# A graph layer whose edge tiles hold 126 edges instead of 128, in chunks of eight tiles instead of four

**Profiler page.** One profiled execution on the slowest core, in us unless ns is written; L12 is line 12 of the kernel. 1 busy time (PEld: TensorE's weight loads), 2 busy tenths in 40 slices (PEclk: granted clock), 3 DMA queues, 4 the chain that ended last, 5 costly groups with the idle time before them and its releaser, 6 DMA issues.

```text
span 3944.1 us, 42448 instructions
## 1 busy us (share of the span) xinstructions
PE 2450.8 (62%) x13796; PEld 2106.9 (53%) x13796; DVE 1421.1 (36%) x1983; ACT 537.5 (14%) x629; POOL 2958.0 (75%) x3133
## 2 busy tenths in 40 slices
PE   6699665555665565556556556655655555666666
PEld 4577555555555555555555555555545555555555
DVE  6437333333333333333333333333333333344433
ACT  6222111110111111101111111111111101111111
POOL 7777777777777777777777777777777777777775
PEclk9569555555555555555555555555555655566555
DMA  8223222222222222222222222222222222333322
GB/s 232 75 77 119 77 86 77 78 78 86 78 77 86 78 78 78 85 78 78 86 77 78 81 83 78 77 86 78 77 83 80 78 77 86 98 108 110 109 82 67
DMA packets 188109, 343.14 MB, mean 87 GB/s; under 512 B 73911, under 2 KB 74999, under 8 KB 187483
## 3 DMA queue, kind: packets, MB, share of 16 engines
q0 software_dynamic: 100000, 205.00, 17.8%
q1 hardware_dynamic: 79457, 121.83, 9.9%
q10 hardware_dynamic: 8406, 13.14, 1.0%
HBM read 326.93 MB, written 12.81 MB: 86 GB/s over the span
## 4 chain that ended last, share of the span: by engine, by line
POOL 73%; issue 24%; DMA 1%; SPq 1%; DVE 0%; ACT 0%; PE 0%; ACTq 0%; POOLq 0%; DVEq 0%
POOL x_all L388 37%; POOL rows L388 36%; DMA table<-rows 0%; ACT h_space L680 0%; SPq L312 0%; SPq L314 0%; DMA b_upd_col<-in_b_upd 0%; DVEq L1022 0%; ACTq L680 0%; DVE space L819 0%; DVE rows L858 0%; POOLq L399 0%; DVE update L1028 0%; POOLq L297 0%; DMA rows<-table,index 0%
## 5 line engine op out<-in xcount | busy, mean ns | idle before, releaser
L388 POOL DMA_INDIRECT x_all<-table,index x1536 | 1451.4, 945 | 467.9 <-issue 467.9
L388 POOL DMA_INDIRECT rows<-table,index x1517 | 1437.3, 947 | 470.2 <-issue 461.9
L465 PE MATMUL pre<-w_attr_sb,attrs 64*128 64x128 f32 x6250 | 798.7, 418 | 1378.5 <-DVE x_all L949 697.5
L465 PEld LDWEIGHTS pre<-w_attr_sb,attrs 64*128 64x128 f32 x6250 | 671.2, 305 | 1457.4 <-DVE x_all L949 715.5
L512 PEld LDWEIGHTS seg<-space,rows 128*128 128x128 f32 x3178 | 582.3, 280 | 60.7 <-issue 49.0
L512 PEld LDWEIGHTS seg<-space,x_all 128*128 128x128 f32 x3072 | 570.5, 283 | 58.5 <-issue 51.9
L512 PE MATMUL seg<-space,rows 128*128 128x64 f32 x3178 | 596.1, 367 | 2.3 <-ACT rows L718 2.3
L949 DVE TENSOR_TENSOR x_all<-pre,x_all 128x1024 f32<-128x1024 f32 x192 | 234.6, 1224 | 973.9 <-DMA x_all<-table,index 973.9
L512 PE MATMUL seg<-space,x_all 128*128 128x64 f32 x3072 | 584.2, 370 | 0.0
L949 DVE TENSOR_TENSOR rows<-pre,rows 128x1024 f32<-128x1024 f32 (+1 forms) x190 | 231.6, 1221 | 875.7 <-DMA rows<-table,index 875.4
L718 ACT ACTIVATE rows<-rows 128x1024 f32<-128x1024 f32 x199 | 210.0, 1055 | 1654.1 <-DVE rows L949 1540.6
(11 more groups left out here) (78 smaller groups left out, 576.5 us busy)
## 6 DMA issues: line engine op xcount, KB each, us to landing
attrs<-in_attr SPq DMA_DIRECT2D x130, 768.0 KB
x_all<-table,index POOLq DMA_INDIRECT x1536, 2.5
rows<-table,index POOLq DMA_INDIRECT x1517, 2.5
table<-rows SPq DMA_DIRECT2D x25, 224.0 KB
h_space<-in_x ACTq DMA_DIRECT2D x13, 224.0 KB
out<-h_space ACTq DMA_DIRECT2D x13, 224.0 KB
x_all<-in_x ACTq DMA_DIRECT2D x12, 224.0 KB
out<-x_all ACTq DMA_DIRECT2D x12, 224.0 KB
```

Source lines behind the costliest of these rows:

```text
L388: pool.indirect_dma_start(slot_rows(j)[:, t, :], None, source, bass.IndirectOffsetOnAxis(index[:, j, t:t + 1], 0))\
L465: return pe.matmul(columns(j, q, PAIR)[:, t * D:(t + 1) * D], attrs[half * K_ATTR:(half + 1) * K_ATTR, j % 2, q, e * P:(e + 1) * P], w_att ...
```

**Old kernel.**

| what | value |
|---|---|
| median of 3 runs | 3948.63 us (3947.44 to 3949.86) |
| profiled execution | 3945.82 us, span 3944.1 us |
| GpSimd (POOL) busy | 2958.0 us, 75% of the span |
| TensorE (PE) busy | 2450.8 us, 62% |
| VectorE (DVE) busy | 1421.1 us, 36% |
| ScalarE (ACT) busy | 537.5 us, 14% |
| granted TensorE clock, mean | 0.594 of full |
| DMA queue of the gathers | 100,000 packets, 205.00 MB, 17.8% of 16 engines' span |

**Task.**

```python
h = jnp.maximum(_layernorm(x, axis=-1), 0.0)          # x: (12500, 128)
# row = src, col = dst, both (400000,); edge_attr: (400000, 64)
m_in = jnp.concatenate([h[row], edge_attr], axis=1)
hid = jax.nn.relu(m_in @ msg_w1 + msg_b1)
messages = hid @ msg_w2 + msg_b2
aggregated = jax.ops.segment_sum(messages, col, num_segments=12500)
u = jax.nn.relu(jnp.concatenate([h, aggregated], axis=1) @ upd_w1 + upd_b1)
return x + u @ upd_w2 + upd_b2
```

**Change tried.** A tile holds 126 edges, so 400,000 edges make 3,175 tiles (3,125 before) and 132 full blocks and a last one of 7 tiles (130 and 5 before); every tile of edges takes partitions 0 to 125. A chunk is as long as a pair, eight tiles, and its window is 80 targets instead of 64, so a block has 3 chunks of 80 columns instead of 6 of 64. The number of nodes, the first stage and the gather call are otherwise as they were. A gather of 126 rows has 14 equal shares of 9 rows where one of 128 has 16 of 8.

```diff
 P = 128
+EDGES = 126
 UNROLL = 5
-TILES = 4
-PAIR = 2 * TILES
+PAIR = 8
 PAIRS = 3
 TILES_B = PAIRS * PAIR
-CHUNKS_B = 2 * PAIRS
 SLOTS = 8
 AHEAD = 5
-CHUNK = TILES * P
-WINDOW = 64
+WINDOW = 80
...
-            return rows[:, j] if j < SLOTS // 2 else rows_late[:, j - SLOTS // 2]
+            return rows[0:EDGES, j] if j < SLOTS // 2 else rows_late[0:EDGES, j - SLOTS // 2]
...
             def gather(source, j, tiles):
                 for t in range(tiles):
-                    pool.indirect_dma_start(slot_rows(j)[:, t, :], None, source, bass.IndirectOffsetOnAxis(index[:, j, t:t + 1], 0))\
+                    pool.indirect_dma_start(slot_rows(j)[:, t, :], None, source, bass.IndirectOffsetOnAxis(index[0:EDGES, j, t:t + 1], 0))\
                         .then_inc(gathered[j][t // PAIR], 16)
...
                 for t in range(tiles):
-                    c, e = q * 2 + t // TILES, t % TILES
-                    last = pe.matmul(seg[:, j % 2, c * WINDOW:(c + 1) * WINDOW], slot_rows(j)[:, q * PAIR + t, :],
-                                     mask[:, j % 2, c, e, :], start=(e == 0), stop=(e == TILES - 1 or t == tiles - 1))
+                    last = pe.matmul(seg[:, j % 2, q * WINDOW:(q + 1) * WINDOW], slot_rows(j)[:, q * PAIR + t, :],
+                                     mask[:, j % 2, q, t, :], start=(t == 0), stop=(t == tiles - 1))
...
                 dve.tensor_tensor(mask[:, j % 2].rearrange("p c t w -> p (c t) w")[:, 0:tiles, :],
-                                  iota[:, 0:WINDOW].unsqueeze(1).to_broadcast([P, tiles, WINDOW]),
-                                  dst_rel[:, bass.ds(b * TILES_B, tiles)].unsqueeze(2)
-                                  .to_broadcast([P, tiles, WINDOW]), ALU.is_equal).then_inc(masks_made, 1)
+                                  iota[0:EDGES, 0:WINDOW].unsqueeze(1).to_broadcast([EDGES, tiles, WINDOW]),
+                                  dst_rel[0:EDGES, bass.ds(b * TILES_B, tiles)].unsqueeze(2)
+                                  .to_broadcast([EDGES, tiles, WINDOW]), ALU.is_equal).then_inc(masks_made, 1)
```

More of the change, by code:

```diff
@@ L1 @@
+import itertools
 import math
@@ L26 @@
 ROWS = 4
-BASES = 8
+BASES = 4
 EPS = 1e-5
@@ L41, in gnn_layer @@
     BLOCKS = src.shape[0]
-    K_ATTR = attr_last.shape[0]
+    K_ATTR = w_attr.shape[0]
     TILES_LAST = src_last.shape[1]
@@ L45, in gnn_layer @@
     LAST = BLOCKS
-    CHUNKS = -(-ALL_TILES // TILES)
+    PAIRS_LAST = -(-TILES_LAST // PAIR)
+    CHUNKS = BLOCKS * PAIRS + PAIRS_LAST
+    COLUMNS = PAIR // 2 * EDGES
     NP = N // (ROWS * UNROLL * 5)
@@ L81, in gnn_layer @@
     REST = range(len(FINISH), GROUPS)
-    assert FINAL in FINISH.values() and len(REST) == 1
+    assert FINAL in FINISH.values() and len(REST) <= 2
     with ExitStack() as ctx:
@@ L149, in gnn_layer @@
                    x_all[0:NP, (J - ROWS) * D:J * D].rearrange("p (r d) -> p r d", r=ROWS)]
-        base_row = h_space[0:1, PAIR * P:PAIR * P + (BLOCKS + 1) * BASES].bitcast(I32)
-        h_t = attrs[:, :, :, :].rearrange("p s q e -> p (s q e)")[:, 0:UNROLL * ROWS * NP].rearrange("p (k e) -> p k e", k=UNROLL)
+        spot = 2 * ROWS * D
+        base_row = h_space[0:1, spot:spot + (BLOCKS + 1) * BASES].bitcast(I32)
+        spot += (BLOCKS + 1) * BASES
+        part = h_space[:, spot:spot + 2 * PAIRS * WINDOW].rearrange("p (s w) -> p s w", s=2)
+        part_wide = h_space[:, spot:spot + WIDE]
+        spot += 2 * PAIRS * WINDOW
+        mask_sum = h_space[0:EDGES, spot:spot + 2 * PAIRS * WINDOW].rearrange("p (s w) -> p s w", s=2)
+        assert PAIR * P <= 2 * ROWS * D and WIDE <= 2 * PAIRS * WINDOW
+        h_t = attrs[:, :, :].rearrange("p s e -> p (s e)")[:, 0:UNROLL * ROWS * NP].rearrange("p (k e) -> p k e", k=UNROLL)
         table_out = rows[0:NP, SLOTS // 2 - 1].rearrange("p t d -> p (t d)")[:, 0:UNROLL * ROWS * D]\
@@ L247, in gnn_layer, with last_one @@
                   (b_upd2_bc[:, :], b_upd2.to_broadcast([P, D]))]
+        def last_one(b):
+            return isinstance(b, int) and b == LAST
         def tiles_of(b, q):
-            return TILES_LAST if isinstance(b, int) and b == LAST else PAIR
-        def chunks_of(b):
-            return -(-TILES_LAST // TILES) if isinstance(b, int) and b == LAST else CHUNKS_B
+            return min(PAIR, TILES_LAST - q * PAIR) if last_one(b) else PAIR
         def pairs_of(b):
-            return 1 if isinstance(b, int) and b == LAST else PAIRS
+            return PAIRS_LAST if last_one(b) else PAIRS
         def pair_slot(j, q):
@@ L287, in exists @@
             b = block_of(i, j)
-            return not isinstance(b, int) or 0 <= b < LAST or (b == LAST and q == 0)
+            return not isinstance(b, int) or 0 <= b < LAST or (b == LAST and q < PAIRS_LAST)
         def rounds_of(i):
@@ L332, in _ @@
             store_table(0)
-            sp.dma_start(index[:, EARLY:SLOTS, :], src[EARLY:SLOTS].rearrange("b p t -> p b t")).then_inc(index_next_loaded, 16)
-            for p, q in ((0, DP // 16 * 16), (DP // 16 * 16, DP)):
-                sp.dma_start(dst_tiles[p:q], dst_rows[p:q]).then_inc(dst_loaded, 16)
+            sp.dma_start(index[0:EDGES, EARLY:SLOTS, :], src[EARLY:SLOTS].rearrange("b p t -> p b t")).then_inc(index_next_loaded, 16)
+            sp.dma_start(dst_tiles, dst_rows).then_inc(dst_loaded, 16)
             store_table(1)
@@ L458, in attr_loaded_for @@
             def attr_loaded_for(i, j):
-                last = exists(i, j) and isinstance(i, int) and block_of(i, j) == LAST
-                pe.wait_ge(attr_loaded[j % 2], (i * (SLOTS // 2) + j // 2) * 16 + (32 if last else 16))
+                pe.wait_ge(attr_loaded[j % 2], (i * (SLOTS // 2) + j // 2) * 16 + 16)
             def attr_product(i, j, q, t, stop):
-                half, e = t // TILES, t % TILES
+                half, e = t // (PAIR // 2), t % (PAIR // 2)
+                start = q * COLUMNS + e * EDGES
                 return pe.matmul(columns(j, q, PAIR)[:, t * D:(t + 1) * D],
-                                 attrs[half * K_ATTR:(half + 1) * K_ATTR, j % 2, q, e * P:(e + 1) * P],
+                                 attrs[half * K_ATTR:(half + 1) * K_ATTR, j % 2, start:start + EDGES],
                                  w_attr_sb[half * K_ATTR:(half + 1) * K_ATTR, :], start=True, stop=stop)
@@ L474, in attr_products @@
                 need(pe, summed, b * PAIRS + (q - 1))
-                order = sorted(range(tiles_of(b, q)), key=lambda t: (t % TILES, t))
-                for t in order:
+                for t in sorted(range(tiles_of(b, q)), key=lambda t: (t % (PAIR // 2), t)):
                     last = attr_product(i, j, q, t, True)
@@ L528, in update_sums @@
                 pe.matmul(spare[:, 0:width], w_both[:, :], part[:, j % 2, 0:width], start=True, stop=False)
-                pe.matmul(spare[:, 0:width], bias_both[:, :], mask_sum[:, j % 2, 0:width], start=False, stop=True)\
+                pe.matmul(spare[:, 0:width], bias_both[0:EDGES, :], mask_sum[:, j % 2, 0:width], start=False, stop=True)\
                     .then_inc(seg_ready, 1)
@@ L547, in wide_sums @@
                     for t in range(tiles):
-                        pe.matmul(spare[:, 0:WIDE], bias_both[:, :], mask_wide[:, t, :], start=(t == 0), stop=False)
+                        pe.matmul(spare[:, 0:WIDE], bias_both[0:EDGES, :], mask_wide[:, t, :], start=(t == 0), stop=False)
                     pe.wait_ge(wide_copied, s * WINDOWS + w + 1)
@@ L633, in edge_loops @@
                 update_sums(*behind(*one, 1))
-                hidden_sums(*one, 2)
-                hidden_sums(*two, 0)
+                for q in range(1, PAIRS_LAST):
+                    hidden_sums(*(one, two)[(q + 1) // PAIRS], (q + 1) % PAIRS)
+                    attr_products(*two, q)
+                for q in range(PAIRS_LAST, PAIRS_LAST + 2):
+                    hidden_sums(*(one, two)[(q + 1) // PAIRS], (q + 1) % PAIRS)
                 update_sums(*one)
@@ L643, in _ @@
             pe.wait_ge(rel_max_made, 1)
-            pe.matmul(spare[0:1, 0:P], rel_max[:, :], identity[:, :], start=True, stop=True).then_inc(rel_max_turned, 1)
+            pe.matmul(spare[0:1, 0:EDGES], rel_max[0:EDGES, :], identity[0:EDGES, 0:EDGES], start=True, stop=True).then_inc(rel_max_turned, 1)
             pe.wait_ge(update_made, after(GROUPS - 1))
@@ L729, in early_normalise @@
                     row = slot_rows(j)[:, q * PAIR + t, :]
-                    last = act.activation(row, row, ACT.Relu, scale=rstd_early[:, s, t:t + 1], bias=shift_early[:, s, t:t + 1])
+                    last = act.activation(row, row, ACT.Relu, scale=rstd_early[0:EDGES, s, t:t + 1], bias=shift_early[0:EDGES, s, t:t + 1])
                 last.then_inc(early_normal, 1)
@@ L803, in _ @@
             for b in sorted(set(FINISH.values())):
-                begins = (b - FINAL) * CHUNKS_B
+                begins = (b - FINAL) * PAIRS
                 later = [at for at in FINISH.values() if at > b]
```

(98 more changed lines are left out.)

117 lines of the change are left out of this document (57 added, 60 removed).

**Outcome.** New time over old: 1.0552, so slower.

The changed kernel takes 4166.3 us (median of 8 runs, 4162.9 to 4168.4) where the kernel before takes 3948.3 us in the same rounds: a ratio of 1.0552, 95% interval 1.054 to 1.0563. It is 218 us slower. The prediction was 3,820 us, faster.

What follows compares the result with a forecast made beforehand. The prediction took GpSimd's issue of gathers as the bound: 3,103 gathers at 1.19 us take 3,692 us, and with the head and tail the time is about 3,820 us. Its range was 3,620 to 4,050 us.

Steps and rivals of the forecast that it cites:

- GpSimd sets the pace: GpSimd issues 3,053 table gathers without waiting for a slot, 1.25 us each, 3,816 us of the span; it stays the bound.
- Chunks and windows lie off the path: VectorE waits about 1,849 us for gathered rows, so larger chunks' effects on VectorE and TensorE do not count.
- 50 more gathers at the old price: On GpSimd, the change adds 50 gathers, 62 us at the old price per gather.
- The price of a gather of 126 rows: On GpSimd, about 0.4 of 1.25 us goes by engines; 14 engines save 0.05 us, rows a little: 1.19 us.
- The rival that the prediction named: GpSimd's gather costs the same or more, through fixed work or a ninth-row step: 4,010 to 4,073 us; slower 0.36.
- its case of a dearer gather: On GpSimd, nine rows per engine take one more step each: 1.27 us per gather, 4,073 us; slower 0.36.

**Why the prediction was wrong.**

**GpSimd sets the pace: right.** The prediction took the time from the gathers that GpSimd issues without a pause, 1.25 us each. In both kernels the gap between two is 0.30 us of issue (only twice in the changed kernel did a slot come free last, and those two gaps are 0.6 us together), and the times follow from the distance between the starts of two gathers, here called a step: 1.251 us before, 1.302 us after. In the run of gathers alone, with all other engines idle, a gather of 128 rows also took 0.944 us busy.

**Chunks and windows lie off the path: right.** With chunks of eight and windows of 80 but tiles of 128 edges, the kernel took 3937.5 us against 3945.1, ratio 0.9982 (0.9972 to 0.9991). They give 8 us back. In the traces, which differ by 10 us, about 4 us of it lie before the last gather and 6 us after it.

**50 more gathers at the old price: right.** They are 50 steps of 1.251 us, 63 us of the loss.

**The price of a gather of 126 rows: wrong, and this turned the result around.** The prediction held that about 0.4 of the 1.25 us goes by the number of engines, so that 14 (the engines that a gather of 126 rows uses, nine rows each) would be cheaper than 16 (of eight rows each, for 128) and a gather would cost 1.19 us. It costs 1.30, and no run shows such a part of 0.4 us. The error is in the sign, not just in the share: in a kernel of gathers alone, 15 engines of 8 rows took 0.978 us busy and 13 of 8 took 0.979, both more than 16 of 8 with 0.944. GpSimd saves nothing on the engines left out. The packets of that trace have, for each engine left out, one more small transfer, of four bytes for each row of a share, beside a 4-byte packet. That these go to the engines left out, and that this is the work that costs, is an inference; what is measured is that with fewer than 16 engines a gather of about the same size takes 0.03 us more. What did vary with size was the number of rows per engine: on 16 engines 2, 4, 6, 7 and 8 rows took 0.863, 0.899, 0.912, 0.925 and 0.944 us, and 5 engines of 25 rows took 1.190; only the step from 8 rows to 9 on 13 engines showed nothing, 0.979 and 0.976.

**The rival that the prediction named, the price fixed or a step more for the ninth row per engine (4,010 to 4,073 us), had the right side but not the largest part.** At an unchanged price the 50 extra gathers would have cost 63 us of the 221. With the kernel before and its gathers cut to 120 rows, 15 engines of 8, the time was 4042.7 us, and cut to 126 rows, 14 engines of 9, it was 4043.0 us: 98 us lost with no gather added, and as much with eight rows per engine as with nine. Nor is it the second packet per engine, which 126 rows of 512 B need (4,096 + 512 B): 126 rows of 256 B, one packet each, cost the same 0.980 us. But in these three runs the program's first gather had 128 rows. Where it had 126, as in the changed kernel, nine rows per engine took 0.996 us and eight (120 rows, one stage of 16 gathers) took 0.982. By that difference the ninth row would be worth 0.014 us x 3,102, an estimate of 43 us, so the rival may have a share in the loss after all. Whether there it is the ninth row or the second packet was not tested, as no gather of 256 B rows ran behind a first one of 126 rows.

**The main cause.** A gather of 126 rows costs GpSimd more than one of 128, 1.302 us per step instead of 1.251, and this makes 158 of the 221 us by which the changed kernel is longer in span. The largest part of it is that such a gather no longer uses all 16 DMA engines. The busy times below are means over the gathers from `table` in three full kernels: 0.9462 us before, 0.9972 us in the changed kernel, and 0.9777 us in the changed kernel with one useless gather of 128 rows put ahead of all others.

| part | how it is measured | us |
|---|---|---|
| leaving 16 engines | 3,102 steps x (0.9777 - 0.9462) us | 98 |
| goes away with one gather of 128 rows ahead of all | 3,102 x (0.9972 - 0.9777) us; by the ratios of the times 55 us | 60 |
| 50 more gathers | 50 x 1.251 us | 63 |
| head, tail and chunks | starts of the first and last gather, and the span | about 0 |

They sum to 221 us, as much as the two traces differ by. The first part also stood alone: the 98 us above, lost by the kernel before with no gather added. The sum of the prediction had no term for the second part. The changed kernel with that useless gather took 4116.2 us, ratio 1.0413 instead of 1.0552 to the kernel before. Among gathers alone the same pair, with and without that first gather, gave 0.977 and 0.996 us, and gathers of 128 rows later in the program did not bring it down. The two sides of these pairs are not known to have run on one chip. Why the first gather would fix the price of later ones stays open; no run looked inside GpSimd's program.

**The range was too narrow for what was known.** The prediction said itself that no row shows the price of 126 rows, and its case of a dearer gather ended at 1.27 us and 4,073 us, which its range up to 4,050 us already left out. A page with one shape of gather bears out no split of its price into parts by engine, by row and fixed. An increase of 4% was as open as the drop of 5%, and each 0.01 us is worth 31 us here.

**What to carry to other kernels.**

Where GpSimd issues indirect DMAs back to back, time goes as their number times the price of one, so fill all 128 partitions: in these runs 128 rows on 16 engines cost less than 126, 120 or 104 rows on fewer. If a gather must be shorter, 112 or 96 rows keep 16 engines and were cheaper than 128 (0.925 and 0.912 us busy against 0.944), though more of them are needed. Before a rewrite rests on the price of a shape that the kernel does not yet use, run a few gathers of each shape by themselves: one such run would have shown the direction here. It should begin as the real program does: the first kernel of gathers alone, which began with 128 rows, gave 0.978 us for 126 rows where the changed kernel has 0.997.

**What was not expected of the hardware.**

- A gather on 13, 14 or 15 engines is dearer for GpSimd than one on 16 with as many rows per engine (0.978 against 0.944 us for 8 rows, 0.953 against 0.925 for 7).
- The price barely depends on bytes: 128 rows of 256, 512 and 1,024 B took 0.944, 0.944 and 0.947 us.
- The size of the program's first gather seems to act on later ones of 126 rows: they cost 0.996 us after a first gather of 126 rows, and 0.97 and 0.987 in turn after one of 128; 128 rows cost 0.945 and 0.947 us, and 120 rows 0.982 and 0.979 us. Single gathers in the same two runs hint that it is about an odd number of rows per engine: 117 rows (13 engines of 9) took 1.00 and 0.97 us, 98 rows (14 of 7) 0.97 and 0.95, but 104 rows (13 of 8) 0.98 both times. It was seen on different chips for the two cases, so the chip is not fully excluded.
